# A causal attention and channel-mixing layer on eight cores: key and value order, DRAM pieces, and the fourth query position in two parts

## The edit

1. The next block's K, Q and V for heads 0 to 3 now come between F and G of the block before; the other twelve heads come in their own block. Block 0 has 50 groups in its steps (62 before), blocks 1 to 6 keep 58, block 7 has 50 (38 before).
2. x, y and the weights lie in DRAM so that one partition's piece is 2 KB of float32 (1 KB once cast to bf16); the four copies of K's weights with halves exchanged are gone. In odd blocks K is made in two matmuls of 64 output columns instead of one of 128.
3. P.V comes two steps later at J = 0 and 1.
4. The channel mixing's token mix goes from VectorE (one instruction a tile) to GpSimd (two: multiply, then add), for blocks 1, 2, 3, 5, 6 and 7; blocks 0 and 4 keep it on VectorE.
5. At J = 3 the first part is now keys 1024 and up with its own maximum; its exponential doesn't wait for the second part. The two parts' products are kept in separate halves of a PSUM bank, scaled by separate factors and added on GpSimd. The transposed factors are 512 columns wide there, 256 before.
6. Matmuls wait for single tiles (m) where they waited for all eight.

```diff
-NW = 32
+NW = 28
 NSLOT = 4
-WROW = 2304
 NPB = 6
 NPT = 5
 NATT = 9
-LAG = (5, 5, 4, 4)
+LAG = (7, 7, 4, 4)
 DUR = 2
 WK = (1, 1, 2, 2)
+RING = ((7, 4, 5), (7, 4, 5), (7,), (7,))
...
 def stage_groups(b):
-    out = []
-    if b == 0:
-        for c in (1, 2, 3):
-            out += heads_groups(0, c)
-        out += eight("R", 0) + eight("F", 0, 0, 4) + [("S", 1, 0)] + eight("F", 0, 4, 8) + [("T", 1, 0)] + eight("G", 0)
+    out = heads_groups(b, 1)
+    if b > 0:
+        out += eight("O", b - 1)
+    out += heads_groups(b, 2) + heads_groups(b, 3) + eight("R", b)
+    if b + 1 < NBLK:
+        out += [("S", b + 1, 0)] + eight("F", b, 0, 3) + [("T", b + 1, 0)] + eight("F", b, 3, 8)
+        out += heads_groups(b + 1, 0) + eight("G", b)
     else:
-        out += heads_groups(b, 3) + eight("O", b - 1) + eight("R", b, 0, 4)
-        if b + 1 < NBLK:
-            out += [("S", b + 1, 0)]
-        out += eight("R", b, 4, 8) + eight("F", b)
-        if b + 1 < NBLK:
-            out += [("T", b + 1, 0)]
-        out += eight("G", b)
-    if b + 1 < NBLK:
-        for c in (0, 1, 2):
-            out += heads_groups(b + 1, c)
+        out += eight("F", b) + eight("G", b)
     return out
...
+DELAY = (1, 1, 0, 0)
+BETWEEN = False
+MIX_POOL = (0, 1, 2)
+ORDER = ("0PAB", "0PAB", "0PAB", "01PAB")
...
-    return (28 if k == "K" and b % 2 else 4 * "KQVRFGO".index(k)) + x // 2
+    return 4 * "KQVRFGO".index(k) + x // 2
...
-    return 64 * b + 4 * (s + 1) - 1 + LAG[b % NJ]
+    return 64 * b + 4 * (s + 1) - 1 + LAG[b % NJ] - (max(0, s - 13) if b % NJ < 2 else 0)
...
+FIRST = (((0,), (1,), (2,), (3,)), ((0, 1), (2, 3)), ((0, 1, 2), (3, 4, 5)), ((0, 1), (4, 5), (2, 3)))
+SECOND = ((), (), (), ((2, 3), (0, 1), (4, 5)))
...
-EV_AT = [[S for S in range(16 * NBLK) if pv_start(S // 16, S % 16) + DUR == g] for g in range(END)]
+EV_AT = [[S for S in range(16 * NBLK) if pv_start(S // 16, S % 16) + DUR + (1 if S // 16 % NJ == 3 and S % 16 < 15 else 0) == g]
+         for g in range(END)]
 REC_AT = [[S for S in range(16 * NBLK) if rec_step(S // 16, S % 16) == g] for g in range(END)]
+
+
+SPREAD_AT = [[S for S in range(16 * NBLK) if rec_step(S // 16, S % 16) + (1 if S // 16 % NJ == 3 else 0) == g]
+             for g in range(END)]
...
-    x_h = nc.dram_tensor("x", [BSEQ, NJ, 128, CH * 512], F32, kind="ExternalInput").ap()
-    w_h = nc.dram_tensor("wall", [NW, 128, 2048], F32, kind="ExternalInput").ap()
+    x_h = nc.dram_tensor("x", [BSEQ, NJ, CH, 128, 512], F32, kind="ExternalInput").ap()
+    w_h = nc.dram_tensor("wall", [NW, 4, 128, 512], F32, kind="ExternalInput").ap()
...
-    y_h = nc.dram_tensor("y", [BSEQ, NJ, 128, CH * 512], F32, kind="ExternalOutput").ap()
-    wtmp_h = nc.dram_tensor("wtmp", [NW, 128, WROW], BF16, kind="Internal").ap()[:, :, 0:2048]
+    y_h = nc.dram_tensor("y", [BSEQ, NJ, CH, 128, 512], F32, kind="ExternalOutput").ap()
+    wtmp_h = nc.dram_tensor("wtmp", [NW, 128, 2048], BF16, kind="Internal").ap()
...
-            e.dma_start(out=wtmp_h[w], in_=w_h[w]).then_inc(d_cast[w], 16)
+            e.dma_start(out=wtmp_h[w].rearrange("p (q f) -> p q f", q=4), in_=w_h[w].rearrange("q p f -> p q f")).then_inc(d_cast[w], 16)
...
+        def mix(b, c):
+
+            e.wait_ge(g_dif, 8 * b + c + 1)
+            if b > 0:
+                e.wait_ge(p_d, NUM[("G", b - 1, 7)] + 1)
+            k = 2 * (CH * sum(1 for i in range(1, b) if (i - 1) % NJ in MIX_POOL) + c)
+            for which in range(2):
+                if which == 1:
+                    e.wait_ge(g_mu, k + 1)
+                m = CH * which + c
+                e.tensor_tensor(out=(xr3, xk3)[which][:, c, :], in0=xk3[:, c, :],
+                                in1=mu2[:, m:m + 1].broadcast_to([128, 512]), op=OP.mult).then_inc(g_mu, 1)
+            for which in range(2):
+                out = (xr3, xk3)[which][:, c, :]
+                e.wait_ge(g_mu, k + 1 + which)
+                e.tensor_tensor(out=out, in0=out, in1=xn3[:, c, 0:512], op=OP.add).then_inc(v_mix, 1)
...
+        def shift(S):
+
+            b, s = S // 16, S % 16
+            k, c = split_ord(b, s), 4 * s % 32
+            e.wait_ge(v_max, parts_before(b) + 8 * s + 8)
+            if k >= 2:
+                e.wait_ge(g_r1, k - 1)
+            e.tensor_tensor(out=ek[S % 2][:], in0=nm[:, c:c + 4], in1=nm0[:, c:c + 4], op=OP.subtract).then_inc(g_dm, 1)
+
+        def row_sum(S):
+
+            b, s = S // 16, S % 16
+            k, c = split_ord(b, s), 4 * s % 32
+            e.wait_ge(a_ek, k + 1)
+            e.wait_ge(a_exp, parts_before(b) + 8 * s + 8)
+            e.tensor_tensor(out=l0[:, c:c + 4], in0=l0[:, c:c + 4], in1=ek[S % 2][:], op=OP.mult).then_inc(g_ls, 1)
+            e.wait_ge(g_ls, 2 * k + 1)
+            e.tensor_tensor(out=l0[:, c:c + 4], in0=l0[:, c:c + 4], in1=l1[:, c:c + 4], op=OP.add).then_inc(g_ls, 1)
+
         def spread(S):
+            k = 2 if S // 16 % NJ == 3 else 1
             e.wait_ge(v_rec, S + 1)
-            if S >= 2:
-                e.wait_ge(d_r[S % 2], 16 * (S // 2))
-            e.tensor_copy(rb[S % 2][:].rearrange("p (t j d) -> p t j d", t=2, j=2),
-                          rec[S % 2][:].rearrange("p (j t) -> p t j", j=2).unsqueeze(3).broadcast_to([128, 2, 2, 64])
-                          ).then_inc(g_rb, 1)
+            if k == 2:
+                e.tensor_tensor(out=rec[S % 2][:, 4:8], in0=rec[S % 2][:, 0:4], in1=ek[S % 2][:], op=OP.mult
+                                ).then_inc(g_r1, 1)
+                e.wait_ge(g_r1, split_ord(S // 16, S % 16) + 1)
+            if S >= 1:
+                e.wait_ge(d_r[(S - 1) % 2], 16 * ((S - 1) // 2 + 1))
+            for w in range(k):
+                op = e.tensor_copy(rb[:][:, 256 * w:256 * w + 256].rearrange("p (t j d) -> p t j d", t=2, j=2),
+                                   rec[S % 2][:, 4 * w:4 * w + 4].rearrange("p (j t) -> p t j", j=2)
+                                   .unsqueeze(3).broadcast_to([128, 2, 2, 64]))
+            op.then_inc(g_rb, 1)
+
+        def join(S):
+
+            b, s = S // 16, S % 16
+            q0 = 256 * (s % 2)
+            e.wait_ge(v_ev, S + 1)
+            if s == 2:
+                e.wait_ge(p_d, NUM[("O", b - 1, 7)] + 1)
+            e.tensor_tensor(out=at3[:, att_slot(b, s // 2), q0:q0 + 256], in0=rr[S % 2][:, 0:256],
+                            in1=rr[S % 2][:, 256:512], op=OP.add).then_inc(g_at, 1)
...
-                    mm = e.matmul(out, w3[:, m, 128 * (x % 2):128 * (x % 2) + 128], rhs, start=f, stop=l)
+                    o = 128 * (x % 2)
+                    if k == "K" and b % 2:
+                        for r in (0, 64):
+                            mm = e.matmul(out[r:r + 64, :], w3[:, m, o + 64 - r:o + 128 - r], rhs, start=f, stop=l)
+                    else:
+                        mm = e.matmul(out, w3[:, m, o:o + 128], rhs, start=f, stop=l)
...
-            if J < 3:
-                chunks, base = range(J + 1), ((u % 4), 2 * (u % 2), 3 * (u % 2))[J]
-            else:
-                chunks, base = (2 * part, 2 * part + 1), 2 * ((2 * u + part) % 3)
+            chunks = range(J + 1) if J < 3 else (range(2, J + 1), range(2))[part]
+            base = base_bank(J, u, part)
...
+                o = 512 * 6 + (256 if J == 3 and kti >= 8 else 0)
                 for j in range(2):
-                    mm = e.matmul(ps[64 * j:64 * j + 64, 512 * 6 + qs:512 * 6 + 256],
+                    mm = e.matmul(ps[64 * j:64 * j + 64, o + qs:o + 256],
                                   vt3[:, kti, 64 * (h0 + j):64 * (h0 + j) + 64], pt_head(b, s, j)[:, kti, qs:256],
-                                  start=(kti == 0), stop=(kti == nk - 1))
+                                  start=(kti == 0 or J == 3 and kti == 8),
+                                  stop=(kti == nk - 1 or J == 3 and kti == 7))
                     if kti == nk - 1:
                         mm.then_inc(p_pv, 1)
...
-        def row_max(b, u):
-            J = b % NJ
+        def row_max(b, u, between):
+            J, i = b % NJ, u % 32
             t = unit(u)[1]
             kext = 512 * J + 128 * (t + 1)
+            c0, c1 = 512 * base_bank(J, u, 0), 512 * base_bank(J, u, 1)
             if J < 3:
-                co = 512 * ((u % 4), 2 * (u % 2), 3 * (u % 2))[J]
                 e.wait_ge(p_qk, chunks_before(b) + (J + 1) * (u + 1))
-                e.tensor_reduce(out=nm[:, u:u + 1], in_=ps[:, co:co + kext], axis=AX.X, op=OP.max, negate=True
+                e.tensor_reduce(out=nm[:, i:i + 1], in_=ps[:, c0:c0 + kext], axis=AX.X, op=OP.max, negate=True
                                 ).then_inc(v_max, 1)
+                between()
             else:
-                c0, c1 = 1024 * (2 * u % 3), 1024 * ((2 * u + 1) % 3)
-                e.wait_ge(p_qk, chunks_before(b) + 4 * u + 2)
-                e.tensor_reduce(out=nm0[:, u:u + 1], in_=ps[:, c0:c0 + 1024], axis=AX.X, op=OP.max, negate=True
+                k1 = kext - 1024
```

(167 more changed lines are left out.)

92 lines of the change are left out of this document (43 added, 49 removed).

## The program it belongs to

```python
# x: (16, 2048, 1024) float32; 16 heads of 64
xn = (x - mean(x)) / sqrt(var(x) + 1e-5)
K, Q, V = split(xn @ W_kqv.T, 3, axis=-1)
K, Q = rope(K), rope(Q)                       # per head
scores = Q @ K.T / 8, masked causally
attn = (softmax(scores) @ V) @ W_o.T
prev = xn shifted by one token, zero first
xr = mu_r * xn + (1 - mu_r) * prev
xk = mu_k * xn + (1 - mu_k) * prev
ffn = sigmoid(xr @ W_r.T) * (relu(xk @ W_k.T)**2 @ W_v.T)
y = x + attn + ffn
```

## Baseline

| | |
|---|---|
| time, median of 3 runs | 1870.33 us (1865.95 to 1921.87) |
| the profiled execution's own time | 1874.68 us |
| its span on the slowest core | 1872.8 us (all cores: 1842.4 to 1872.8) |
| PE / DVE / ACT / POOL busy | 75% / 59% / 43% / 33% of the span |
| DMA packets | 680512, of them 618896 under 512 B; 348.10 MB |
| DMA queues | hardware 79.9%, software 17.6% of 16 engines' span |

### Its profile

One profiled execution on the slowest core, in us unless ns is written; L12 is line 12 of the kernel. 1 busy time (PEld: TensorE's weight loads), 2 busy tenths in 40 slices (PEclk: granted clock), 3 DMA queues, 4 the chain that ended last, 5 costly groups with the idle time before them and its releaser, 6 DMA issues.

```text
span 1872.8 us, 30561 instructions; the slowest of 8 cores (1842.4 to 1872.8 us)
## 1 busy us (share of the span) xinstructions
PE 1398.8 (75%) x8832; PEld 654.8 (35%) x8832; DVE 1101.2 (59%) x1609; ACT 799.0 (43%) x1504; POOL 611.0 (33%) x647
## 2 busy tenths in 40 slices
PE   4446498798777777677678997799778777866765
PEld 1222144344333334233334343344333343323322
DVE  3232167458645787467785366447755687756662
ACT  0113223364446345466443332264436544565541
POOL 7124452462233422224122553345224422101100
PEclk8778799899989999798888999899889998877766
DMA  9999988999999999999988987999999999997895
GB/s 162 142 171 167 166 155 188 243 188 209 201 246 184 174 193 199 231 179 173 184 165 179 204 166 161 221 212 196 196 224 199 175 206 192 228 180 144 161 162 109
DMA packets 680512, 348.10 MB, mean 186 GB/s; under 512 B 618896, under 2 KB 633248, under 8 KB 680352
## 3 DMA queue, kind: packets, MB, share of 16 engines
q1 hardware_dynamic: 657792, 295.81, 79.9%
q0 software_dynamic: 22560, 50.35, 17.6%
HBM read 186.65 MB, written 33.55 MB: 118 GB/s over the span
## 4 chain that ended last, share of the span: by engine, by line
PE 30%; SPq 23%; DMA 17%; issue 12%; DVE 11%; ACT 4%; POOL 2%; DVEq 0%; ACTq 0%; POOLq 0%
PE ps L629 20%; SPq L392 14%; DMA pt<-pbuf 7%; DMA swp<-swp 5%; DMA rr<-rb 4%; PE ps L682 4%; DVE nm L794 3%; PE ps L705 3%; SPq L374 3%; SPq L399 3%; DVE nm L799 2%; SPq L356 2%; ACT pbuf L879 1%; SPq L379 1%; ACT pbuf L875 1%
## 5 line engine op out<-in xcount | busy, mean ns | idle before, releaser
L875 ACT ACTIVATE pbuf<-ps,nm 128x128 bf16<-128x128 f32 (+11 forms) x384 | 366.3, 954 | 732.2 <-DVE nm L794 666.2
L794 DVE TENSOR_REDUCE nm<-ps 128x1 f32<-128x128 f32 (+11 forms) x384 | 389.6, 1018 | 305.6 <-PE ps L687 249.2
L682 PE MATMUL ps<-ktil,qdup 64*128 64x512 bf16 (+3 forms) x1280 | 266.2, 377 | 180.5 <-ACT pbuf L879 111.5
L629 PE MATMUL ps<-xn,wbuf 128*128 128x512 bf16 x1024 | 268.2, 408 | 67.1 <-DVE ktil L760 40.5
L629 PE MATMUL ps<-xr,wbuf 128*128 128x512 bf16 x1024 | 280.3, 423 | 41.2 <-POOL xr L478 17.7
L494 POOL CAST rb<-rec 128x256 bf16<-128x256 f32 x128 | 61.4, 480 | 693.4 <-DVE rec L818 693.1
L705 PE MATMUL ps<-pt,vtok 128*64 128x256 bf16 (+1 forms) x2304 | 183.6, 290 | 105.6 <-DMA pt<-pbuf 70.3
L879 ACT ACTIVATE pbuf<-ps,nm 128x1024 bf16<-128x1024 f32 x128 | 142.6, 1114 | 245.2 <-DVE ps L804 215.4
L682 PEld LDWEIGHTS ps<-ktil,qdup 64*128 64x128 bf16 x1280 | 67.6, 94 | 413.5 <-issue 411.6
L799 DVE TENSOR_REDUCE nm<-ps 128x1 f32<-128x1024 f32 x128 | 156.1, 1220 | 59.0 <-PE ps L682 58.6
L705 PEld LDWEIGHTS ps<-pt,vtok 128*64 128x64 bf16 x2304 | 119.6, 116 | 145.1 <-issue 130.1
(11 more groups left out here) (60 smaller groups left out, 1563.7 us busy)
## 6 DMA issues: line engine op xcount, KB each, us to landing
wbuf<-wtmp SPq DMA_DIRECT2D x220, 512.0 KB, 4.9
swp<-swp SPq DMA_DIRECT2D x128, 128.0 KB, 3.6
y<-rt POOLq DMA_DIRECT2D x32, 512.0 KB, 8.0
wtmp<-wall POOLq DMA_DIRECT2D x28, 512.0 KB, 20.2
xn<-x POOLq DMA_DIRECT2D x32, 256.0 KB, 9.8
pt<-pbuf SPq DMA_TRANSPOSE x512, 4.7
rt<-x POOLq DMA_DIRECT2D x32, 256.0 KB, 7.3
qdup<-qdup SPq DMA_DIRECT2D x48, 128.0 KB, 4.5
```

The source lines that it names most:

```text
L629: mm = e.matmul(out, w3[:, m, 128 * (x % 2):128 * (x % 2) + 128], rhs, start=f, stop=l)
L682: mm = e.matmul(ps[:, co:co + N], qd4[r:r + 64, h // 2, chn % 2, 128 * t:128 * t + 128], kt4[r:r + 64, h // 2, chn, 0:N], start=True, stop ...
L794: e.tensor_reduce(out=nm[:, u:u + 1], in_=ps[:, co:co + kext], axis=AX.X, op=OP.max, negate=True).then_inc(v_max, 1)
L875: e.activation(P[:, 0:kext], ps[:, co:co + kext], AF.Exp, bias=nm[:, u:u + 1], scale=1.0, accum_out=l0[:, u:u + 1]).then_inc(a_exp, 1)
```

## Expected

No single engine was taken to bound the span (PE busy 75%, VectorE 59%, the rest waits in turn), so each stage had its price: 1870 - 45 - 30 + 15 - 15 - 15 + 19 + 6 = 1805 us, range 1735 to 1868.

## Measured

Change in run time: -5.5%.

The changed kernel took 1773.24 us (1759.34 to 1809.26) beside 1874.38 us for the kernel before: a ratio of 0.945, 95% interval 0.936 to 0.954. Measured a second time, in the round of the later experiments, it took 1774.21 us, ratio 0.947 (0.944 to 0.951). The second is the base for the experiments. By it the gain is 5.3%, about 99 us.

A forecast was written before the change was run, and what follows sets the result against it.

The forecast's parts named there:

- K in halves: TensorE, matmuls of K: two halves take 336 ns, 74 more than a full one, times 256: 19 us lost.
- First exponential released by its own maximum: J = 3: banks come free about one reduction sooner, 45 of TensorE's 111.5 us wait for the first exponential gained.
- The smaller DRAM pieces and wider factor transposes: DMA queues: both load queues that are full, with the dropped casts in return: 6 us lost.
- Twelve groups out of block 0: TensorE: some 96 matmuls leave block 0, 30 us gained; 15 us paid in the last block, where PE is busier.
- The mix off VectorE: VectorE: 96 instructions at 0.9 us leave it, 85 us, mostly off the path: 15 us gained.
- Later P.V: P.V: coming later cuts at the 70.3 us that it waits for transposes: 15 us gained.
- The way to the other side: DMA queues set the pace, TensorE's gains are worthless, GpSimd's factors hold up P.V's evacuation at J = 3: 1890 us.

## Looking back

### Why the prediction was right, and which steps were wrong

The forecast was 1805 us, range 1735 to 1868, faster by over 2% at 0.64. Measured were 1773.24 us, inside the range and on the right side. The sum was right in sign but foresaw 65 us of gain where about 99 came, and the main shortfall is a term with the wrong sign. Its other errors partly cancel. The wait, the order and the mix were together put 38 us too high; the DRAM pieces and K in halves together 47 us too low. With these terms put right the sum would give 74 us, and the other 25 are in none of its terms. So that the total came within 35 us is in part luck.

**The main cause.** The two largest measured parts make 56 of the 99 us. Their prices are differences of ratios to the kernel before, each taken on the same chip, since chips differ by 0.7%; each is known to about 15 us. The first exponential at the fourth position no longer waits for the second part's maximum: with that wait alone put back the kernel took 1829.08 us, ratio to the kernel before 0.963 where the changed kernel has 0.947, so it is worth 1.6% or 29 us. The second is the DRAM layout in shorter pieces: with the old layouts put back the kernel took 1814.62 us, ratio 0.962, so it is worth 1.4% or 27 us. With these two, the old order and the mix on VectorE put back together, it took 1858.88 us, ratio 0.992: the four make 84 of the 99 us. Taken singly the four sum to 64; whether the 20 us between are interaction or uncertainty stays open.

**First exponential released by its own maximum: taken as 45 us, is 29.** The mechanism was right. The exponentials' wait for maxima fell from 215.4 to 98.1 us, and with the wait put back only blocks 3 and 7, the two at the fourth position, grew by more than 4 us, by 14 and 24. Mis-sized was how much of TensorE's 111.5 us wait for banks would go: 28 us of it went (83.1 are left, and 113.1 are back with the old wait), because the exponential now meets the next limit, the transposing DMA that empties its output buffers (98.9 us of wait where there were 29.8, and 36.1 again once the old wait is back). The 29 us are the wait's alone: what separate factors for the two parts cost on GpSimd wasn't taken out.

**The smaller DRAM pieces and wider factor transposes: taken as 6 us lost, the DRAM layouts alone are 27 us gained.** This is the step that failed. It priced the pieces as load on full queues. The number of packets did rise, from 680512 to 707080, and the weights' casts themselves land later, at a median of 30.0 us in place of 20.2, as the issue rows of the two pages show, before and then changed:

```profile
wtmp<-wall POOLq DMA_DIRECT2D x28, 512.0 KB, 20.2
```

```profile
wtmp<-wall POOLq DMA_DIRECT2D x24, 512.0 KB, 30.0
```

But a transfer of the other queue gets through sooner beside them. Four copies at the start, which the first scores wait for, land after 10.6 us where they took 18.3, and take 17.9 again with the weights' layout alone put back; that kernel's first row maximum comes at 71.1 us in place of 63.8. It gives back 22 us in all (ratio 0.959). While the copies were under way, a packet of the casts took 0.43 us in the kernel before (4 KB, median) and 0.10 us in the changed one (1 KB), and the copies' own queue moved its 1.7 to 1.8 MB in 22 and in 13 us. The Trainium skill, page "DMA: Bandwidth & Descriptors", section "Queues, rings and completion order", says that a DMA engine takes turns between queues and empties a whole packet of one before it goes to the next. These packet times agree with that rule: longer packets of the casts make each turn longer that the copies wait out. That the turns are the reason is still argued and not shown, and the padding of the cast rows, put back in the same run, wasn't tried alone. The start and block 0 hold 15 of the 22 us; the rest lies in blocks after the last cast, and which transfer carries it isn't shown. The wider factor transposes and the dropped casts, in the same term, weren't tried.

**Twelve groups out of block 0: taken as 30 us gained there and 15 lost in the last block, net 15; net about 4.** The two flows were right in size: with the order alone put back block 0 took 220.1 us (changed: 195.2) and the last block 267.3 (changed: 285.7), 25 us against 18. With block 4, 5 us shorter under the old order, little of the 7 us between them is left (that chip was also 0.7% slower for the kernel before, 1 to 2 us a block). At 1791.84 us, ratio 0.949, the order can't be told from nothing. The last block gained only 3 us in the whole change as what the removed wait gave there (24 us) the moved groups nearly took back (18). That both flows came near is partly luck, as both stages were read off windows that aren't these blocks. The one from 60 to 210 us, with PE busy 82.76 of 150 us, leaves out the fuller 92 us at the end of block 0, whose PE is busy 154.32 of 230 us on that core; the one from 1470 to 1750 us begins 101 us before the last block. Block 0's gain of 35 us over the kernel before is thus about 25 us of moved work. With the weights' layout put back it took 199.9 us and with all layouts 204.9, so 5 to 10 us more are the faster DMA.

**The mix off VectorE: taken as 15 us, is about 4.** With it back on VectorE the kernel took 1790.54 us, ratio 0.949, though VectorE had 71 us more work. At 58% busy VectorE had the room. The 4 us are within the uncertainty of 11.

**K in halves: taken as 19 us lost, is about 5.** In the changed kernel's groups by form (busy us, mean ns, idle before) both kinds stand side by side:

```profile
L754 PE MATMUL ps<-xn,wbuf 128*128 128x512 bf16 x768 | 217.0, 429 | 82.5 <-DVE ktil L877 37.3 <-POOL xn L378 13.8 <-DVE xn L378 13.4
...
L752 PE MATMUL ps<-xn,wbuf 128*64 128x512 bf16 x512 | 77.0, 444 | 16.6 <-POOL xn L378 8.8 <-DVE ktil L877 6.4 <-DVE rt L889 1.1
```

A full matmul is 217.0 / 768 = 0.283 us of busy time, two of 64 output columns are 2 x 77.0 / 512 = 0.301 us: 0.018 us more, times 256 matmuls of K. The estimate of 0.074 us came from P.V's matmuls, whose moving side is only 256 columns. This is busy time in one trace; the exchange of whole for halves wasn't run.

**Later P.V: taken as 15 us.** Its wait for transposes fell from 70.3 to 32.6 us, but it wasn't tried alone. It lies in the untested rest of about 15 us with K in halves, the waits for single tiles, the dropped casts and the separate factors.

**The way to the other side, that the DMA queues set the pace, GpSimd's factors hold up P.V's evacuation and 1890 us result.** It didn't happen: one wait between VectorE and ScalarE is worth 29 us while the queues stay full. TensorE's wait for the evacuation of P.V, 30.8 us before, is 33.7 us now. But it names what comes next. The queue that issues the transposes is issuing in 88% of block 3 (82% before), the first at the fourth position, and ScalarE's wait for it rose from 94.6 to 237.3 us over the span.

### What to carry to other kernels

Judge the length of DRAM pieces also by what they stand in front of, and not by their own transfer time alone: here the casts became slower and the kernel faster, as short copies of another queue, on which the first scores wait, landed sooner. Price a shift of work between stages at both ends and expect most of it to come back (here 25 us out of block 0, 18 into block 7); work taken off VectorE, busy 62% with it, gave nothing here that could be measured. When a wait is removed, look up what the same instruction waits for next, and price the gain with that in view: here 28 of 111.5 us went. And look at a block on all cores before reading its clock: the slowest core's 0.75 stood beside 0.84 on six of eight.

### What the runs showed of the hardware that wasn't expected

- Copies of 32 partitions (128 KB in the issue rows) landed in 10.6 us beside casts in pieces of 2 KB and in 17.9 us beside casts in pieces of 8 KB into padded rows.
- In one trace, two matmuls of 64 output columns, into the two halves of a bank's partitions, took 0.301 us of busy time together, and one of 128 took 0.283, at 512 moving columns.
- TensorE's granted clock in the last block, as the median of the eight cores, was 0.84 before, 0.90 after, 0.86 with the order put back and 0.87 with the wait put back. In the kernel before, the two cores at 0.73 and 0.74 needed 300 us for this block and 210 to 211 us of busy time for 1270 matmuls, while those of the others that ran as many were 191 to 192 us busy at 0.84. Why the clock differs, and how much of the last block's time it gave back, wasn't tried by itself.
